# A decoder block on eight cores: attention batch by batch, and pair products summed by transposes

## What was changed

The units of batch 0 come first, then those of batch 1. x is no longer loaded a second time: transposes of the turned x seed the sums of the output projection. The sine and cosine tables are a transfer of their own. The second half of the first queries and keys is split; `v0` stays plain. Four PSUM banks instead of two take the projections. The reduction over the pair products is gone: TensorE accumulates eight rows and x1 by transposes, and VectorE reads x1 from PSUM. `o3` has a place over x's tiles. The orders of all queues change, and waits that the order already gives are dropped.

```diff
-UNITS = [(0, 0), (0, 1), (1, 0), (2, 0), (3, 0), (1, 1), (2, 1), (3, 1)]
+UNITS = [(0, 0), (1, 0), (2, 0), (3, 0), (0, 1), (1, 1), (2, 1), (3, 1)]
...
-RING = 3
+WO_BUFS = 3
+HELD = (2, 4)
...
-WHOLE_NAMES = ["q0a", "q0b", "k0a", "k0b", "v0"]
-SPLIT_NAMES = ["o0"]
+WHOLE_NAMES = ["q0a", "k0a", "v0"]
+SPLIT_NAMES = ["q0b", "k0b"]
...
+    wo_late = Map(nc, x_at).joined("wo3", HEADS_AT_ONCE)
...
-    ps_qk = bank[2:4]
+    ps_qk = [bank[i] for i in (1, 0, 3, 2, 1, 0, 3, 2, 1, 3, 0, 2, 1, 2, 3, 2)]
...
                 elif name == "o3":
-                    sp.wait_ge(r_done, LOCAL)
+                    sp.wait_ge(qk_projected, HEADS)
+                    sp.wait_ge(v_projected, LOCAL * HEAD_GROUPS)
+                    sp.wait_ge(x_seeded, LOCAL)
...
             load("q0a")
             load("k0a")
-            sp.dma_start(consts, consts_d).then_inc(consts_in, 16)
             load("q0b")
+            load_first("waves", waves, waves_in)
+            load("v0")
             load("k0b")
-            load("v0")
             load("q1")
             load("k1")
...
             def put_x(b):
-                nc.tensor.matmul(ps_r[b], ident, x_tok[:, b], start=True, stop=False)
+                for k in range(BLK):
+                    mm = nc.tensor.matmul(ps_r[b][:, k * P:(k + 1) * P], xT_raw[:, k, b], ident, start=k == 0, stop=False,
+                                          is_transpose=True)
+                mm.then_inc(x_seeded, 1)
...
             def put_x1_back(b):
-                pe.wait_ge(x1_set, b + 1)
-                clear_u_bank(b)
-                nc.tensor.matmul(ps_n[b][:, DIM:], ident, x1[b], start=True, stop=False)
+                pe.wait_ge(x1_put, b + 1)
+                for k in range(BLK):
+                    row = z[b][:, k, GDIM].rearrange("p g c -> p (g c)")
+                    nc.tensor.matmul(ps_n[b][:, DIM + k * P:DIM + (k + 1) * P], row, ident, start=k == 0, stop=False,
+                                     is_transpose=True)
             def add_rows(b):
-                pe.wait_ge(upper, UPPER_DONE[b] - 1)
-                pe.wait_ge(lower, LOWER_DONE[b] - 1)
-                for r in range(ROWS_TURNED[b]):
+                pe.wait_ge(upper, b + 1)
+                pe.wait_ge(last_made, b + 1)
+                pe.wait_ge(lower, b + 1)
+                for r in range(GDIM):
                     for k in range(BLK):
                         row = z[b][:, k, r].rearrange("p g c -> p (g c)")
-                        nc.tensor.matmul(ps_n[b][:, DIM + k * P:DIM + (k + 1) * P], row, ident, start=False, stop=False)
+                        mm = nc.tensor.matmul(ps_n[b][:, DIM + k * P:DIM + (k + 1) * P], row, ident, start=False,
+                                              stop=r == GDIM - 1 and k == BLK - 1, is_transpose=True)
+                mm.then_inc(rows_added, 1)
...
             def upper_products(b, first, end):
-                    src = z[b][:, :, GDIM, :, i:i + 1].to_broadcast([P, BLK, GROUPS, n])
+                    src = x1_row(b)[:, :, :, i:i + 1].to_broadcast([P, BLK, GROUPS, n])
...
-            def sum_products(b):
-                src = z[b][:, :, ROWS_TURNED[b]:GDIM if ROWS_TURNED[b] else GDIM + 1].rearrange("p k i g c -> p k (g c) i")
-                nc.vector.tensor_reduce(u[b].rearrange("p k g c -> p k (g c)"), src, AX_X, ALU.add).then_inc(u_set, 1)
...
+            def x1_row(b):
+                return ps_x1[b][:, 0:DIM].rearrange("p (k g c) -> p k g c", k=BLK, c=GDIM)
```

More of the change, by code:

```diff
@@ L60 @@
 H_GROUPS = [[(0, 3), (3, 7), (7, 9)], [(0, 3), (3, 7), (7, 8), (8, 9)]]
-H_READY = [[2, 4, 5], [2, 4, 5, 6]]
+H_READY = [[1, 3, 4], [1, 3, 4, 5]]
 PIECES = [[(0, 2), (2, 4), (4, 6), (6, 8)], [(0, 2), (2, 4), (4, 6), (6, 7), (7, 8)]]
-GATED_BEFORE = (0, len(PIECES[0]) + 1)
-TURNED_BEFORE = (0, len(H_GROUPS[0]))
 DOWN_PIECES = [slice(0, 4), slice(4, EXPERTS + 1)]
-WHOLE_NAMES = ["q0a", "q0b", "k0a", "k0b", "v0"]
-SPLIT_NAMES = ["o0"]
-SPLIT_NAMES += [t + str(hg) for hg in range(1, HEAD_GROUPS) for t in "qkvo"]
+FIRST_COLUMNS = {}
+for _name, _columns in (("xT", BLK * LOCAL * SEQ), ("q0a", WIDE), ("k0a", WIDE), ("waves", 3 * SEQ), ("q0b", WIDE), ("k0b", WIDE),
+                        ("v0", BLK * WIDE)):
+    _at = max((end for _, end in FIRST_COLUMNS.values()), default=0)
+    FIRST_COLUMNS[_name] = (_at, _at + _columns)
+WHOLE_NAMES = ["q0a", "k0a", "v0"]
+SPLIT_NAMES = ["q0b", "k0b"]
+SPLIT_NAMES += [f"o{i}" for i in range(HEAD_GROUPS)]
+SPLIT_NAMES += [t + str(hg) for hg in range(1, HEAD_GROUPS) for t in "qkv"]
 SPLIT_NAMES += ["gs"] + [f"g{e}" for e in range(EXPERT_PAIRS)] + [f"d{i}" for i in range(len(DOWN_PIECES))]
@@ L111, in joined, with program @@
         return both, raw
-def program(nc, xT_d, x_d, ctxT_d, w_q, w_k, w_v, w_o, toe_d, gu_d, down_d, consts_d, out):
+def program(nc, first_d, ctxT_d, w_q, w_k, w_v, w_o, toe_d, gu_d, down_d, consts_d, out):
     keep = Map(nc, (nc.sbuf_base + 31) // 32 * 32)
[L117 to L120, removed]
+    consts = keep("consts", [P, 2 * P + EXPERTS + GROUPS])
+    ident, mask = (consts[:, i * P:(i + 1) * P] for i in range(2))
+    iota, skip = consts[:, 2 * P:2 * P + EXPERTS], consts[:, 2 * P + EXPERTS:]
+    waves = keep("waves", [P, 3 * P])
+    sines, cos = waves[:, 0:2 * P].rearrange("p (h t) -> p h t", h=2), waves[:, 2 * P:]
     half_neg = keep("half_neg", [P, 1])
+    x_at = keep.offset
     xT_hi, xT_lo = (keep(f"xT_{n}", [P, BLK, LOCAL, SEQ], F32R) for n in ("hi", "lo"))
     xT_raw = keep("xT_raw", [P, BLK, LOCAL, SEQ])
-    x_tok = keep("x_tok", [P, LOCAL, DIM])
+    wo_late = Map(nc, x_at).joined("wo3", HEADS_AT_ONCE)
+    keep.offset = max(keep.offset, x_at + 2 * 4 * HEADS_AT_ONCE * DIM)
     ctxT = keep("ctxT", [P, BLK, LOCAL, SEQ])
@@ L133, in program @@
     w_end = keep.offset
-    for i in range(RING):
+    for i in range(WO_BUFS):
         wo.append(keep.joined(f"wo{i}", HEADS_AT_ONCE))
+    wo.append(wo_late)
     gu_hi, gu_lo, gu_raw = keep.split("gu", [P, BLK, GU_COLS])
@@ L145, in program @@
     rot_at = keep.offset
-    rot = keep("rot", [P, RING * 2 * HEAD_PAIRS, 2, LOCAL, SEQ])
+    rot = keep("rot", [P, sum(HELD) * 2 * HEAD_PAIRS, 2, SEQ])
     z = [Map(nc, at)(f"z{b}", [P, BLK, GDIM + 1, GROUPS, GDIM]) for b, at in enumerate((kv_at, rot_at))]
@@ L151, in program @@
     crossed = [keep(f"crossed{i}", [P, 2, LOCAL * SEQ]) for i in range(2)]
-    v = [[keep(f"v{i}_{b}", [P, WIDE]) for b in range(LOCAL)] for i in range(RING)]
+    v = [[keep(f"v{b}_{i}", [P, WIDE]) for i in range(HELD[b])] for b in range(LOCAL)]
     prob = [keep(f"prob{i}", [P, HEADS_AT_ONCE, SEQ]) for i in range(2)]
@@ L182, in program @@
     bank = [nc.alloc_psum_tensor(f"bank{i}", [P, WIDE], F32)[:] for i in range(8)]
-    ps_r = [bank[b][:, 0:DIM] for b in range(LOCAL)]
-    ps_qk = bank[2:4]
-    ps_v = ps_pT = bank[4]
+    ps_r = [bank[i][:, 0:DIM] for i in (0, 1)]
+    ps_qk = [bank[i] for i in (1, 0, 3, 2, 1, 0, 3, 2, 1, 3, 0, 2, 1, 2, 3, 2)]
+    ps_v = {(0, 0): bank[4], (0, 1): bank[4], (1, 0): bank[4], (1, 1): bank[4], (2, 0): bank[4], (2, 1): bank[4], (3, 0): bank[4], (3, 1): bank[4]}
+    ps_pT = [bank[i] for i in (4, 4, 4, 4, 4, 4, 4, 4)]
     ps_s = [bank[5], bank[7]]
[L187 to L193, removed]
+    ps_o = [bank[i] for i in (6, 6, 6, 6, 6, 6, 6, 6)]
+    ps_y = [bank[i] for i in (6, 6, 6, 6, 6, 6)]
+    ps_x1 = [bank[i] for i in (2, 4)]
+    ps_n = [bank[i] for i in (5, 6)]
+    ps_shared = [bank[i] for i in (3, 0)]
+    ps_g = [[bank[i] for i in (0, 7, 5, 4)], [bank[i] for i in (7, 6, 0, 4, 1)]]
+    ps_h = [[bank[i] for i in (1, 0, 1)], [bank[i] for i in (7, 3, 4, 1)]]
+    ps_d = [bank[i][:, 0:DIM] for i in (2, 5)]
     semaphore = nc.alloc_semaphore
-    xT_in, consts_in, ctx_x_in = (semaphore(n) for n in ("xT_in", "consts_in", "ctx_x_in"))
+    xT_in, waves_in, consts_in, ctx_in = (semaphore(n) for n in ("xT_in", "waves_in", "consts_in", "ctx_in"))
     toe_in = [semaphore(f"toe_in{i}") for i in range(len(TOE_LOADS))]
@@ L213, in program @@
         "stats_set", "moments_set", "var_set", "rstd_set"))
[L214 to L217, removed]
+    shared_gated, shared_silu_set, shared_h_set, top_set, at_set, atf_set, tanh_set, sig_set, chosen, probs_set = (semaphore(n) for n in (
+        "shared_gated", "shared_silu_set", "shared_h_set", "top_set", "at_set", "atf_set", "tanh_set", "sig_set", "chosen", "probs_set"))
+    gated, silu_set, h_set, h_turned, hT_hi, hT_lo, downed = ([semaphore(f"{n}{b}") for b in range(LOCAL)] for n in (
+        "gated", "silu_set", "h_set", "h_turned", "hT_hi", "hT_lo", "downed"))
+    out_set = semaphore("out_set")
     out_done = [semaphore(f"out_done{b}") for b in range(LOCAL)]
@@ L236, in weights @@
         if kind == "o":
-            both, raw = wo[int(i) % RING]
+            both, raw = wo[int(i)]
             return both[:, :, 0], both[:, :, 1], raw[:, :, 1]
@@ L243, in weights, with slot_of @@
         return gu_hi[:, :, at], gu_lo[:, :, at], gu_raw[:, :, at]
+    def slot_of(hg, b):
```

(230 more changed lines are left out.)

491 lines of the change are left out of this document (167 added, 324 removed).

## The computation

```python
x = layernorm(x + attention(x))            # 16 heads of 128, rotary, causal; x is (16, 128, 256)
x = layernorm(x + xattn(ctx, ctx, x))
x = layernorm(x + ffn(x))                  # 8 experts, top 2, and a shared one

def xattn(k, v, q):                        # 16 groups of positions x 8 channels, L = 256
    kv  = einsum('bhil,bhjl->bijhl', k, v) # k = v = ctx: products of pairs of channels, symmetric
    out = causal_convolution(kv, ssm_kernel) + kv * D
    return einsum('bijhl,bhil->bjhl', out, q)
```

## Where the time went without the edit

| | before |
|---|---|
| time, median of 3 (lowest to highest) | 130.13 us (129.53 to 130.76) |
| span of the profiled execution, slowest core (all cores) | 128.3 us (126.9 to 128.3) |
| TensorE busy, products (share of the span) | 113.2 us (88%) |
| VectorE | 94.8 us (74%) |
| ScalarE | 57.4 us (45%) |
| GpSimd | 58.3 us (45%) |
| chain that ended last, by engine | PE 48%, DVE 18%, DMA 15%, issue 9% |
| loaded from HBM | 15.16 MB |

### Its profile

How to read it: one execution, slowest core, us unless ns; L and a number is a source line. 1 busy time by engine, 2 the same in 40 slices (tenths; PEclk the granted TensorE clock), 3 DMA queues, 4 the chain that set the end, 5 groups by cost and what they waited for, 6 DMA issues and landing times.

```text
span 128.3 us, 2277 instructions; the slowest of 8 cores (126.9 to 128.3 us)
## 1 busy us (share of the span) xinstructions
PE 113.2 (88%) x792; PEld 100.3 (78%) x792; DVE 94.8 (74%) x248; ACT 57.4 (45%) x147; POOL 58.3 (45%) x72
## 2 busy tenths in 40 slices
PE   6993998999999999999999999799068998999960
PEld 6882757799999999799898999689056787987950
DVE  0208594879866789898999856769978998766831
ACT  3100308807930698653372964967104253126600
POOL 0000344999695593439709890483943400101001
PEclk9999599988888999999999999999998699999999
DMA  3799969995689920003998100000000000000101
GB/s 91 93 283 419 318 249 300 225 298 206 142 277 341 346 92 0 0 5 137 268 321 301 40 0 0 0 5 5 0 0 0 0 0 0 5 0 0 41 0 41
DMA packets 8122, 15.55 MB, mean 121 GB/s; under 512 B 560, under 2 KB 4272, under 8 KB 8112
## 3 DMA queue, kind: packets, MB, share of 16 engines
q1 hardware_dynamic: 8112, 15.42, 38.6%
HBM read 15.16 MB, written 0.26 MB: 120 GB/s over the span
## 4 chain that ended last, share of the span: by engine, by line
PE 48%; DVE 18%; DMA 15%; issue 9%; ACT 4%; SPq 2%; POOL 1%; POOLq 0%; DVEq 0%; ACTq 0%
DMA gu_raw<-in_gu 9%; DMA consts<-in_consts 6%; DVE u L1023 5%; PE bank L368 5%; PE bank L398 5%; PE bank L370 4%; PE bank L369 4%; PE bank L464 3%; PE bank L424 3%; PE bank L366 3%; PE bank L465 2%; PE bank L525 2%; PE bank L526 2%; PE bank L605 2%; DVE bank L916 2%
## 5 line engine op out<-in xcount | busy, mean ns | idle before, releaser
L910 DVE TENSOR_TENSOR crossed<-bank,consts 128x512 f32<-128x512 f32 x16 | 11.0, 690 | 10.8 <-DMA consts<-in_consts 4.8
L1228 POOL TENSOR_TENSOR wq_lo<-wq_raw,wq_hi 128x1024 fp32r<-128x1024 f32 x3 | 7.1, 2378 | 17.1 <-ACT wq_hi L715 17.1
L732 ACT ACTIVATE prob<-prob,nmax 128x128 f32<-128x128 f32 x32 | 12.4, 391 | 4.4 <-DVE nmax L937 4.4
L1233 POOL TENSOR_TENSOR prob<-prob,rinv 128x512 f32<-128x512 f32 x8 | 9.2, 1154 | 11.3 <-DVE rinv L943 11.3
L916 DVE TENSOR_TENSOR bank<-bank,consts 128x512 f32<-128x512 f32 x16 | 11.2, 698 | 0.3
L926 DVE TENSOR_TENSOR rot<-bank,crossed 128x512 f32<-128x512 f32 x16 | 11.0, 689 | 0.4
L1243 POOL TENSOR_TENSOR kv<-ctxT 128x128 f32<-128x128 f32 (+7 forms) x32 | 10.5, 367 | 0.0
L398 PEld LDWEIGHTS bank<-rot 64*128 64x128 f32 x128 | 8.1, 195 | 2.6 <-DVE rot L926 1.4
L398 PE MATMUL bank<-rot 64*128 64x128 f32 x128 | 9.7, 293 | 0.5 <-DVE rot L926 0.5
L937 DVE CUSTOM_DVE_ANT_0 prob<-bank,consts 128x128 f32<-128x128 f32 x32 | 7.4, 286 | 3.7 <-PE bank L398 3.6
L1228 POOL TENSOR_TENSOR wv_lo<-wv_raw,wv_hi 128x1024 fp32r<-128x1024 f32 x3 | 7.3, 2437 | 4.7 <-ACT wv_hi L715 4.7
(11 more groups left out here) (129 smaller groups left out, 331.0 us busy)
## 6 DMA issues: line engine op xcount, KB each, us to landing
wv_raw<-in_w_v SPq DMA_DIRECT2D x4, 512.0 KB, 8.1
wo_raw<-in_w_o SPq DMA_DIRECT2D x4, 512.0 KB, 8.0
gu_raw<-in_gu SPq DMA_DIRECT2D x4, 512.0 KB, 10.4
wq_raw<-in_w_q SPq DMA_DIRECT2D x3, 512.0 KB, 6.3
wk_raw<-in_w_k SPq DMA_DIRECT2D x3, 512.0 KB, 4.9
toe<-in_toe SPq DMA_DIRECT2D x2, 640.0 KB, 7.0
toe<-in_toe SPq DMA_DIRECT2D x2, 384.0 KB, 9.5
down_raw<-in_down SPq DMA_DIRECT2D x1, 640.0 KB, 8.2
```

What stands on the lines that cost most here:

```text
L732: e = nc.scalar.activation(prob[i % 2][:, j], prob[i % 2][:, j], ACT.Exp, bias=nmax[i % 2][:, j:j + 1], scale=-1.0, accum_out=rsum[i % 2][ ...
L910: nc.vector.tensor_tensor(to, at, sines.unsqueeze(2).to_broadcast([P, 2, LOCAL, SEQ]), ALU.mult).then_inc(cross_set, 1)
L1228: nc.gpsimd.tensor_tensor(lo, raw, hi.bitcast(F32), ALU.subtract).then_inc(lo_set[name], 1)
```

## Measured

The edit saved 6.5% of the run time.

The kernel after the change took 122.24 us (median of four executions; the kernel before beside it 130.44 us). The ratio is 0.9349, with a 95% interval of 0.9233 to 0.9465: faster.

The account below looks back on a forecast made before the run. TensorE was taken as the limit in the middle, VectorE's chain from 80 to 100 us; 2.3 + 1 + 1.5 + 1 = 5.8 us off 130.1 gave 124.3, with new waits 124.6 us, range 119.5 to 129.0.

Parts of the forecast that it names:

- The reductions: VectorE's sums over the pair products, replaced by TensorE transposes: 2.3 us off for batch 0, 1 us for batch 1.
- The order of the units: Four batch 0 units in a row start its layer norm one unit earlier, under batch 1's attention: 1.5 us off.
- The split first projections: Two first projections become split: TensorE loses 3.4 us of work, counted as 1 us off because of VectorE.
- The loads: Loading later weights sooner (gate weights' transfer, 11.11 us) may help the middle, where TensorE is the limit: counted as nothing.
- The way to 132 us: Slower case: late output weights over x's tiles and reordered splits hold up TensorE in the middle; slower given 0.12.

## Afterwards

### Why the prediction came out as it did

The kernel took 122.24 us where 124.6 us was forecast, inside the range of 119.5 to 129.0 us and faster, as given 8 chances in 10. The main cause is the one named first: VectorE's two reductions lay on the path that sets the end, and the new order of the queues lets their removal count. With them put back into the new kernel it took 127.46 and 128.83 us, against 120.94 and 121.56 us, 6.9 us more by the means, and TensorE stood idle 7.9 of 30 us instead of 0.5; removed from the old kernel alone they gave 1 us. The place was right; three sizes were not, and two parts were missing. That the sum of 5.8 us came near is partly luck: a term for which nothing was found stands beside terms that were too small.

- **The reductions, forecast at 2.3 us for batch 0 and 1 us for batch 1.** Putting them back lengthened the step between the two layer norms by 3.4 us for each batch; up to 1.8 and 1.6 us of that, by an estimate, belong to VectorE's other work that then stood ahead of them. The term of batch 1 looks mis-sized most: the forecast let other instructions of TensorE fill the wait. But the reduction of 2.75 us stands between batch 1's products and its second layer norm, and that norm comes 6.5 us later with the reductions back (105.2 and 98.7 us), 3.4 us of which arise in this step.
- **The order of the units, forecast at 1.5 us.** With the old order in the new kernel its median core ended 3.7 us later, and one execution took 125.26 us. The layer norm of batch 0 then comes 4.3 us later, and TensorE, whose queue has that norm's transposes next, waits 1.84 us for it, and 1.16 us for the next unit's probabilities.
- **The split first projections, forecast at 1 us.** With them plain again the kernel took 120.40 us, no more than with them split. The forecast took 3.27 us for eight plain products from a stretch where TensorE had waited 2.04 us and its granted clock had fallen to 0.50. At 1.00 the eight take 1.89 us and twelve split ones 1.69 us, so the work saved was 0.4 us and not 3.4 us. The forecast cut the 3.4 us to 1 us because VectorE begins only when the tables land; whether VectorE holds TensorE back there is not shown, as from 20 to 30 us both are busy for 9.9 us or more of 10, with the projections split or plain.
- **x1 read from PSUM, not in the sum.** With x1 read from SBUF instead, the kernel took 123.48 us and its median core ended 2.2 us later. VectorE's eight products of batch 1 take 1.87 us with x1 from PSUM and 3.38 us with both inputs from SBUF while GpSimd works. The Trainium skill (SBUF — State Buffer, "Who interferes with whom") states that a VectorE instruction with two SBUF inputs contends with a GpSimd instruction that reads SBUF, and that one with at most one SBUF input outside its two-port modes does not; these durations agree.
- **TensorE's clock, not in the sum.** In the kernel before it was granted at 0.50 from 95 to 100 us on five cores, after TensorE had waited for the first reduction, and the path from batch 0's first norm to the end takes 1.3 to 1.5 us longer there than on the core that kept 1.00. In the kernel after every core keeps 1.00 from 50 to 105 us. Only these differences between cores show it; no run takes the clock by itself.
- **The loads, counted as nothing.** The wait of 11.11 us for gate weights is gone from the chain, and another has come: the last key weights take 9.56 us to land, ScalarE casts them before it copies turned probabilities, and on the slowest core TensorE stands idle 2.37 us from 39.5 us for that copy; its clock is then 0.83 from 40 to 50 us. Three other cores are busy 10.00 of 10.00 us there at 1.00, and end 3.6 to 4.4 us earlier. What the new order of the loads and the four banks bring was not taken apart: the last projection ends at 54.8 to 55.3 us in the four runs with the new start and at 56.1 to 57.2 us in the three with the old one, so 0.8 to 2.4 us.
- **The way to 132 us**, by output weights that land late over x's tiles, did not come about: TensorE is busy all 40 us from 50 to 90.

The parts do not add. Undone one at a time, the reductions, the units and the reading from PSUM cost 6.9, about 3.7 and about 2.2 us, and the whole gain is 8.5 us (the ratio of 0.9349 of 130.44 us). And the transposes alone, in the old kernel, gave 0.7% (ratio 0.9932), which is 1 us, or 1.7 us on the median core (6.5 us in the new one). The forecast priced each part in the old schedule and summed; in the new one batch 0's norm comes early, the products are not slowed by GpSimd and no weight split holds up the small instructions on the path, and there the same transposes are worth up to 6.9 us. Which of the three lets them count is not shown. Three queues changed around the transposes in the old kernel moved nothing further (0.9930): VectorE's products from SBUF then ran into GpSimd's work and took 4.88 us instead of 2.05 us, and TensorE waited 2.45 us for them. That reading of x1 from PSUM would free that kernel's gain is argued from the two traces, and was not tried there.

### What to carry to other kernels

Price a shortened step in the schedule that it will run in: the same replacement of two reductions by transposes gave 1 us with the old order and up to 6.9 us with the new one. Look at the granted clock of the stretch from which a price is taken: eight products were priced at 3.27 us that take 1.89 us at 1.00. When an engine's big instruction leaves the path, look in the trace for the small ones behind it (here an inverse deviation of 0.55 us behind a split of 2.35 us), and for what VectorE and GpSimd will now do at the same time. A second operand that already lies in PSUM can be read there: here that one line was worth 2.2 us of the median core.

### What the runs showed of the hardware that was not expected

Sixteen 32-bit transposes that accumulate into one PSUM bank took 1.75 us at a clock of 1.00, 0.11 us each, no more than plain transposes of the same size (0.44 us for four). VectorE's eight products with both inputs in SBUF took 2.05 us with GpSimd mostly idle and 2.92, 3.38 and 4.88 us in three places with GpSimd at work. In the last of these a single product of 160 columns, begun 0.18 us after a GpSimd split of 2.49 us, took 2.49 us; in the kernel after the same product took 0.32 us. With one input in PSUM the eight took 1.84 and 1.87 us in the kernel after, with GpSimd at work beside most of the first and all of the second.
